# A decoder layer on one core: weight pieces behind the state, output statistics parted from additions, passage and opening reordered, last output tile in two halves

## The chip, the core and the metric

The kernel runs on one core of a Trainium2 chip. A core has a matrix engine (TensorE, PE in the profile; PEld is its loading of weights), a vector engine (VectorE, DVE), a scalar engine (ScalarE, ACT), a general engine (GpSimd, POOL) and one that issues transfers (SyncE, SP). Each walks its own list of instructions in order and waits on semaphores for the others. Tiles live in on-chip memory; PE writes into eight "banks". The metric is the time of one execution on the device, in microseconds (us).

## What is computed

One layer, post-norm, for x of 4 batches x 512 positions x 512 channels: a chunked linear attention with 16 heads, a cross-attention whose queries and keys both come from a context of 512 x 256 per batch, and a gated FFN of width 1536.

```python
q, k, v = (silu(x @ W) for W in (Wq, Wk, Wv))        # 16 heads of 32
# chunks of 128 positions, state S carried from chunk to chunk:
scores  = (q_c @ k_c.T) * D                            # D = exp(ld * distance), causal
o_c     = scores @ v_c + (q_c @ S) * q_decay
S       = chunk_decay * S + (k_c * k_decay).T @ v_c
gate    = (x @ Wg1) @ Wg2
o       = rmsnorm_per_head(o * sigmoid(gate)) * w
x1      = layernorm(x + o @ Wo)
# cross-attention
query, key = ctx @ xWq.T + bq, ctx @ xWk.T + bk
x2      = layernorm(x1 + softmax(query @ key.T) applied to x1)
# FFN, its three weights rounded to float8_e4m3
out     = layernorm(x2 + ((silu(x2 @ gate_w * gs) * (x2 @ up_w * us)) @ down_w) * ds)
```

## The kernel before

Matrix products are made in parts: a value is split into a high and a low half (`_hi`, `_lo`), and two or three products are added in a bank, so that a 512 x 512 product of 128 columns is twelve matmuls.

**Order.** Every engine walks one and the same hand-written list of stages and does its own share of each: `first_batch_start` (the opening), then a loop `Fori` over `heads(i, i+1) + outputs_and_values(i, i+1)` for batches 0 to 2, then `last_batch`, in which stages marked "X" of the cross-attention of batch 0 are woven in (called the passage below), then the FFN pipeline: for each batch i twelve inner tiles (L760, 16 matmuls each) and four down tiles (L773), with the cross-attention of batch i+1 put between inner tiles by the table `X_STAGES`. A stage that stands early in the list stands early on every engine.

**Attention stages**, per group g of 128 channels: "q" and "k" (L1283), "scores" (L1319), "probs" (DVE multiplies four banks by the decay, L1485), "state" (PE L1340, DVE L1495 and L1503), "values" (PE L1250 from probs, L1253 from the state), "gate" (L1349), "gated" (DVE og), "ss" (sums of squares on PE, L1358, then a power on POOL), "wide" and "heads_back" (the norm's factor spread over the heads, and multiplied in), "ot" (the transposed result), "k_turned" (PE L1303 turns k, after ACT's kn), "v" (L1294, four tiles a batch), "x" (L1269 turns the input), "g1" and "wo" (gate and output weights). "out" c adds PE's result to x on DVE (L1536), takes the statistics (L1539, L1541), and does the layernorm multiply of tile c-1 (L1448), whose `rstd` POOL makes (L1124, L1127); "end" does that of tile 3. SP stores the tiles behind it.

**Weight pieces.** The FFN weights are rounded to float8 in 36 pieces, nine a batch: "prep" (b, r). For one, SP loads `raw`, DVE makes two `magic` operations (L1461, L1464) and POOL one addition (L1096) and one subtraction (L1102). `raw` and `magic` have two slots each, so piece r+2 is loaded behind piece r.

**Opening.** ACT issues the loads of the decay factors (`ldb`, L1138; `ldp`, L1141) and makes decay masks (L1164), xt_hi (L1174), and qdec (L1149). SP issues x, the first 128 columns of wq and wk (L976; they land in the tiles wdn and wgu), wv (L978, in probs), and the rest. DVE makes xt_lo (L1470) and splits wq and wk (L1397, L1399).

**Passage and FFN entry.** Of the squares of the weights (24 pieces, in four quarters) POOL makes 4, ACT 14 and DVE 6; they feed a bound from which `finish_scales` works out the scale of each block of the down weights. ACT (L611) and DVE (L817) then scale six blocks each. PE's cross-attention stages are "ctx" (L696 turns the context `cn`, then ct_hi and ct_lo), "qk", "en" (energies, and in the same stage softmax's end and its division), "x1t", "at", "xm" (L681) and "x2t".

**Tail.** A down tile is multiplied by down_b (DVE L945), POOL adds x2 (L576), DVE takes the statistics (L936, L938), POOL makes rstd (L539, L542), DVE the layernorm (L930), and SP stores it.

## Time and profile before

| | before |
|---|---|
| median of three runs | 700.56 us (697.81 to 703.69) |
| profiled execution | 704.36 us |
| its span (first to last instruction) | 702.6 us |
| PE busy | 658.6 us (94%) |
| DVE busy | 402.5 us (57%) |
| POOL busy | 319.0 us (45%) |
| ACT busy | 223.4 us (32%) |

The profile is one execution. "Busy" is the time in which an engine ran instructions, so PE's share says how far the kernel is filled with matmuls. Beside it stands the granted clock of PE, as a share of 2.4 GHz: a busy PE at 0.50 does half the work in its time. A timeline row ends with how long its engine was idle ahead of it and which engine, tile and line ended that. The chain of waits is followed back from the last instruction.

### The profile page before, as it was taken

The numbers are of one execution on the slowest core, as the hardware profiler recorded it, in microseconds if no ns is written. First come the engines' busy times: TensorE is split into PE (matmuls) and PEld (weight loads), VectorE is DVE, ScalarE is ACT, GpSimd is POOL, SyncE is SP. The second block draws the span as 40 slices with busy tenths as digits, with TensorE's granted clock in tenths as the row PEclk, the third lists the DMA queues.
The fourth block names the chain that finished last, engine by engine and source line by source line (L and its number), as shares of the span: only waits on it lengthen the run. The fifth ranks groups of instructions, "written<-read, shape, count | busy, mean of one in ns | idle before, by whom it ended". The sixth has DMA issues, their size and how long they took to land.

```text
span 702.6 us, 11714 instructions
## 1 busy us (share of the span) xinstructions
PE 658.6 (94%) x4377; PEld 433.8 (62%) x4388; DVE 402.5 (57%) x723; ACT 223.4 (32%) x438; POOL 319.0 (45%) x326
## 2 busy tenths in 40 slices
PE   4999998999989998997898999999999999999994
PEld 3767786777867786775684556545564455644442
DVE  4656727664566636566786755367553675545423
ACT  6233430334124420244535541135311353103310
POOL 1967545557346644554553323343233432326324
PEclk9999999999999999797899999999999999999998
DMA  6403213321113205321004002020010100001001
GB/s 217 131 29 106 77 31 105 90 75 45 60 53 112 74 15 151 80 87 30 16 31 165 1 5 57 16 75 0 15 45 15 45 0 0 0 15 45 1 1 60
DMA packets 29390, 38.18 MB, mean 54 GB/s; under 512 B 8880, under 2 KB 13232, under 8 KB 29360
## 3 DMA queue, kind: packets, MB, share of 16 engines
q1 hardware_dynamic: 28640, 37.77, 17.7%
q8 instruction: 18, 0.29, 0.2%
q10 hardware_dynamic: 720, 0.01, 0.1%
q14 instruction: 12, 0.10, 0.0%
HBM read 29.39 MB, written 8.39 MB: 54 GB/s over the span
## 4 chain that ended last, share of the span: by engine, by line
PE 79%; DVE 8%; POOL 4%; issue 3%; DMA 2%; ACT 2%; DVEq 0%; SPq 0%; POOLq 0%; ACTq 0%
PE bank L760 22%; PE bank L773 11%; PE bank L1283 11%; PE bank L681 10%; PE bank L1294 6%; PE bank L696 3%; PE bank L1253 3%; PE bank L1250 3%; PE bank L1358 2%; PE bank L1319 2%; PE bank L1386 2%; DVE probs L1485 1%; DMA wdn<-in_L_attn_Wq_dram 1%; DMA raw<-in_L_ffn_gate_w_dram 1%; PE bank L1303 1%
## 5 line engine op out<-in xcount | busy, mean ns | idle before, releaser
L760 PE MATMUL bank<-x2t_hi,wgu 128*128 128x512 f16 x384 | 145.7, 380 | 3.2 <-DVE fu L924 2.9
L760 PE MATMUL bank<-x2t_lo,wgu 128*128 128x512 f16 x384 | 145.5, 379 | 0.0
L570 POOL TENSOR_TENSOR fu_lo<-fu,fu_hi 128x512 f16<-128x512 f32 x48 | 55.7, 1161 | 135.9 <-ACT fu_hi L639 135.7
L1096 POOL TENSOR_TENSOR raw<-raw,magic 128x512 f32<-128x512 f32 x36 | 46.1, 1281 | 100.5 <-DVE magic L1464 100.5
L773 PE MATMUL bank<-wdn,fu_lo 128*128 128x512 bf16 x192 | 72.8, 379 | 0.6
L645 ACT ACTIVATE th<-bank,tanh_scale 128x512 f32<-128x512 f32 x48 | 32.9, 686 | 114.6 <-PE bank L760 114.6
L773 PE MATMUL bank<-wdn,fu_hi 128*128 128x512 bf16 x181 | 68.6, 379 | 0.0
L760 PEld LDWEIGHTS bank<-x2t_hi,wgu 128*128 128x128 f16 x384 | 37.5, 98 | 49.6 <-issue 4.5
L760 PEld LDWEIGHTS bank<-x2t_lo,wgu 128*128 128x128 f16 x384 | 37.6, 98 | 41.7
L919 DVE SCALAR_TENSOR_TENSOR tu<-th,bank 128x512 f32<-128x512 f32 x48 | 32.9, 685 | 37.4 <-ACT th L645 37.2
L1119 POOL TENSOR_TENSOR rs<-ss_e,neg_half 128x16 f32<-128x16 f32 x16 | 47.0, 2941 | 8.4 <-DVE ss_e L1519 8.4
L924 DVE SCALAR_TENSOR_TENSOR fu<-bank,fuse_scale,tu 128x512 f32<-128x512 f32 x48 | 36.0, 751 | 15.4 <-PE bank L760 15.1
L1485 DVE TENSOR_TENSOR probs<-bank,decay 128x512 f32<-128x512 f32 x64 | 39.7, 681 | 4.6 <-PE bank L1319 3.6
L945 DVE TENSOR_TENSOR y<-bank,down_b 128x512 f32<-128x512 f32 x16 | 11.1, 691 | 52.0 <-issue 30.9
L539 POOL TENSOR_TENSOR ve<-mv,eps_tile 128x1 f32<-128x1 f32 x32 | 9.6, 301 | 63.5 <-DVE mv L938 49.5
L1250 PE MATMUL bank<-probs,v 128*32 128x128 f32 x512 | 26.9, 297 | 9.4 <-DVE probs L1485 6.1
L1190 ACT ACTIVATE qf<-bank 128x512 f32<-128x512 f32 x16 | 9.6, 597 | 81.7 <-PE bank L1283 81.5
L639 ACT ACTIVATE fu_hi<-fu 128x512 f16<-128x512 f32 x48 | 29.8, 622 | 10.0 <-DVE fu L924 10.0
L773 PEld LDWEIGHTS bank<-wdn,fu_hi 128*128 128x128 f16 x192 | 18.8, 98 | 22.4 <-issue 0.8
L1102 POOL TENSOR_TENSOR wgu<-raw,magic 128x512 f32 (+1 forms) x24 | 30.8, 1284 | 3.9 <-POOL raw L1096 3.4
L773 PEld LDWEIGHTS bank<-wdn,fu_lo 128*128 128x128 f16 x192 | 18.8, 98 | 21.7
L1283 PE MATMUL bank<-xt_hi,wq_hi 128*128 128x512 f32 x64 | 27.9, 436 | 4.3 <-DVE xt_lo L1470 4.3
(192 smaller groups left out, 1480.8 us busy)
## 6 DMA issues: line engine op xcount, KB each, us to landing
xy<-in_x_dram SPq DMA_DIRECT2D x32, 256.0 KB, 3.6
x_scratch<-xy SPq DMA_DIRECT2D x16, 256.0 KB, 3.2
x1n<-x_scratch SPq DMA_DIRECT2D x16, 256.0 KB, 2.7
out_dram<-y SPq DMA_DIRECT2D x16, 256.0 KB, 2.0
raw<-in_L_ffn_gate_w_dram SPq DMA_DIRECT2D x12, 256.0 KB, 2.9
raw<-in_L_ffn_up_w_dram SPq DMA_DIRECT2D x12, 256.0 KB, 2.7
raw<-in_L_ffn_down_w_dram SPq DMA_DIRECT2D x12, 256.0 KB, 2.6
cn<-in_ctx_dram SPq DMA_DIRECT2D x4, 512.0 KB, 4.4
```

The lines of the kernel that those rows point to most:

```text
L570: nc.gpsimd.tensor_tensor(fu_lo[:, f, :], fu[:, f % 2, :], fu_hi[:, f, :], ALU.subtract).then_inc(flo_done, 1)
L645: nc.scalar.activation(th[:, f % 2, :], bank[f % 2][:], ACT.Tanh, scale=tanh_scale[:, f:f + 1]).then_inc(th_done, 1)
L681: mm = nc.tensor.matmul(out_, a(k), bb(k), start=(k == 0 and q == 0), stop=(k == len(ks) - 1 and q == 2))
L760: mm = nc.tensor.matmul(bank[first_bank + f % 2][:], wgu[:, w, k, f * P:(f + 1) * P], xt[:, k, :], start=(k + q == 0), stop=(k == K - 1 an ...
L773: mm = nc.tensor.matmul(bank[4 + t % 2][:], fa[:, f, t * P:(t + 1) * P], wdn[:, f, :], start=(f + q == 0), stop=(f == FT - 1 and q == 1))
L924: nc.vector.scalar_tensor_tensor(out=fu[:, f % 2, :], in0=bank[2 + f % 2][:], scalar=fuse_scale[:, f:f + 1], in1=tu[:, f % 2, :], op0=ALU. ...
L1096: nc.gpsimd.tensor_tensor(piece, piece, magic[:, r % 2, :], ALU.add).then_inc(raw_added, 1)
L1119: nc.gpsimd.tensor_tensor(rs[:, g, :], ss_e[:, g, :], neg_half[:], ALU.pow).then_inc(rs_ready, 1)
L1250: mm = nc.tensor.matmul(bank[4][j * HD:(j + 1) * HD, span], v[:, c, cols], probs[:, c, j, :], start=(c == 0), stop=(c == 0), skip_group_ch ...
L1283: mm = nc.tensor.matmul(bank[n % 2][:], wt["w" + name][:, k, g * P:(g + 1) * P], xt[:, k, :], start=(k + i == 0), stop=(k == K - 1 and i = ...
L1294: mm = nc.tensor.matmul(bank[n % 2][:], xt[:, k, t * P:(t + 1) * P], wt["wv"][:, k, :], start=(k + i == 0), stop=(k == K - 1 and i == 2))
L1485: nc.vector.tensor_tensor(probs[:, :, j, :], bank[SC_BANK[j]][:].rearrange("p (c s) -> p c s", c=C), decay[:, g, j, :].unsqueeze(1).to_bro ...
```

## The change

- **Weight pieces.** prep(b, 0) leaves the end of the batch before (and the opening) and stands behind state(b, 0); SP loads piece 2 of a batch behind the store of the last layernorm tile.
- **out, stats, norm.** "out" is parted in three stages: addition, statistics, layernorm multiply. In the passage x2t 2 3 goes between the last addition and its statistics.
- **Opening.** The first pieces of wq and wk are issued on ACT's queue, ahead of ldb and ldp. SP waits for wk's before it issues wv. wv_hi is made by ACT, wv_lo by DVE and POOL, two blocks each. All four x tiles go ahead of the split of wq and wk; k_turned goes ahead of v 2.
- **Passage.** X qk goes ahead of the last ss, scores and probs; "soft" (reciprocal and division) is parted from "en"; prep 6, x1t and at move by a place or two; ACT makes all 20 of the squares that ACT and DVE shared.
- **FFN entry.** The down weights are scaled by DVE alone, one block behind each inner tile of batch 0. `X_STAGES` has ctx at inner tile 0.
- **Tail.** In the last batch statistics follow the multiply at once; the last tile is made in two halves of 256 columns in two banks, with DVE's addition in POOL's place.

```diff
                     st += [("q_decay",) + later, ("state", b, g)]
+                    if g == 0:
+                        st.append(("prep", b, 0))
...
-                        ("v", nb, 2), ("heads_back", b, g), ("ot", b, g), ("v", nb, 3), ("out", b, 0), ("prep", b, 8),
-                        ("out", b, 1), ("out", b, 2), ("prep", nb, 0), ("out", b, 3), ("end", b)]
+                        ("v", nb, 2), ("heads_back", b, g), ("ot", b, g), ("v", nb, 3), ("out", b, 0), ("stats", b, 0), ("prep", b, 8),
+                        ("out", b, 1), ("stats", b, 1), ("norm", b, 0), ("out", b, 2), ("stats", b, 2), ("norm", b, 1),
+                        ("out", b, 3), ("stats", b, 3), ("norm", b, 2), ("norm", b, 3)]
...
-                    ("ss", b, g - 1), ("X", "qk"), ("state", b, g), ("prep", b, 5), ("wide", b, g - 1), ("X", "en", 0, 1),
-                    ("heads_back", b, g - 1), ("values", b, g, 0), ("values", b, g, 1), ("ot", b, g - 1),
-                    ("values", b, g, 2), ("gate", b, g), ("values", b, g, 3), ("gated", b, g),
-                    ("X", "x1t", 0, 1), ("ss", b, g), ("X", "en", 2, 3), ("prep", b, 6), ("wide", b, g),
-                    ("X", "x1t", 2, 3), ("prep", b, 7), ("X", "at", 0, 1), ("heads_back", b, g), ("ot", b, g),
+                    ("X", "qk"), ("ss", b, g - 1), ("scores", b, g), ("probs", b, g), ("state", b, g), ("prep", b, 5),
+                    ("wide", b, g - 1), ("X", "en", 0, 1), ("heads_back", b, g - 1), ("values", b, g, 0),
+                    ("values", b, g, 1), ("X", "soft", 0, 1), ("ot", b, g - 1), ("values", b, g, 2), ("gate", b, g),
+                    ("values", b, g, 3), ("prep", b, 6), ("gated", b, g),
+                    ("X", "x1t", 0, 1), ("ss", b, g), ("X", "en", 2, 3), ("X", "soft", 2, 3), ("wide", b, g),
+                    ("prep", b, 7), ("X", "x1t", 2, 3), ("heads_back", b, g), ("ot", b, g), ("X", "at", 0, 1),
...
-            X_STAGES = [[], [("ctx",)], [("qk",)], [("en", 0, 1)], [("x1t", 0, 1)], [("en", 2, 3)], [("x1t", 2, 3)],
+            X_STAGES = [[("ctx",)], [], [("qk",)], [("en", 0, 1), ("soft", 0, 1)], [("x1t", 0, 1)],
+                        [("en", 2, 3), ("soft", 2, 3)], [("x1t", 2, 3)],
...
-                        for n in range(*share(SQ_ACT, SQ_DVE, st[1])):
+                        for n in range(*share(SQ_ACT, SQ, st[1])):
...
-                    for f in range(1, FT, 2):
-                        nc.vector.tensor_scalar(wdn[:, f, :], wdn[:, f, :], back[:, f:f + 1], None, ALU.mult
-                                                ).then_inc(wdn_done, 1)
...
+                    if i == 0:
+                        nc.vector.tensor_scalar(wdn[:, f, :], wdn[:, f, :], back[:, f:f + 1], None, ALU.mult
+                                                ).then_inc(wdn_done, 1)
...
+                    if last_tile(i, t):
+                        dve.wait_ge(x2k_ready, n)
+                        for h, cols in enumerate(HALVES):
+                            dve.wait_ge(dn_ps, n + h)
+                            nc.vector.tensor_tensor(y3[:, t, cols], bank[4 + t % 2 + h][:, cols], down_b[:, cols], ALU.mult
+                                                    ).then_inc(dn_done, 1)
+                            dve.wait_ge(dn_done, 2 + n + h)
+                            nc.vector.tensor_tensor(y3[:, t, cols], y3[:, t, cols], x2k[:, t, cols], ALU.add
+                                                    ).then_inc(y3_ready, 1)
+                            dve.wait_ge(y3_ready, n + h)
+                            nc.vector.bn_stats(bst4[:, h, :], y3[:, t, cols])
+                        dve.drain()
+                        nc.vector.bn_aggr(mv3[:, t, :], bst4[:]).then_inc(mv3_ready, 1)
+                        return
...
-                for w, dst, src in (("wq", wq_raw, wq), ("wk", wk_raw, wk)):
-                    sp.dma_start(dst[:, :, FIRST], src.rearrange("(k p) n -> p k n", p=P)[:, :, FIRST]
-                                  ).then_inc(wqk_loaded[w, "first"], 16)
+                sp.wait_ge(wqk_loaded["wk", "first"], 16)
                 sp.dma_start(wv_raw, wv.rearrange("(k p) n -> p k n", p=P)).then_inc(wv_loaded, 16)
...
+                    elif name == "norm":
+                        store_x1(b, a[0])
+                        if a[0] == C - 1 and not isinstance(b, int):
+                            load_raw(b + 1, 2)
...
+                        for w, dst, src in (("wq", wq_raw, wq), ("wk", wk_raw, wk)):
+                            act.dma_start(dst[:, :, FIRST], src.rearrange("(k p) n -> p k n", p=P)[:, :, FIRST]
+                                          ).then_inc(wqk_loaded[w, "first"], 16)
                         act.dma_start(ldb[:], ld.rearrange("(a h) -> a h", a=1).to_broadcast([P, H])
                                       ).then_inc(ldb_loaded, 16)
```

The order on DVE from the end of one batch, across the loop's branch, into the next one's group 0. Before (L1461 and L1464 are the weight piece, L1536 the addition, L1539 and L1541 the statistics, L1448 the layernorm multiply):

```order
L1461 TENSOR_SCALAR magic<-raw 128x512
L1464 TENSOR_SCALAR magic<-magic 128x512
L1536 TENSOR_TENSOR xy<-bank,xy 128x512
L1539 BN_STATS bst<-xy 128x6
L1541 BN_AGGR mv<-bst 128x2
L1448 TENSOR_SCALAR xy<-xy,mv,rstd 128x512 x2
L311 REGISTER_ALU
L311 COMPARE_AND_BRANCH
L1485 TENSOR_TENSOR probs<-bank,decay 128x4x128 x4
L1495 TENSOR_TENSOR state<-bank,head_rows 128x384
```

And after (L1491 and L1494 are the weight piece, L1566, L1571, L1573 and L1478 the addition, statistics and multiply):

```order
L1566 TENSOR_TENSOR xy<-bank,xy 128x512
L1571 BN_STATS bst<-xy 128x6
L1573 BN_AGGR mv<-bst 128x2
L1478 TENSOR_SCALAR xy<-xy,mv,rstd 128x512 x2
L319 REGISTER_ALU
L319 COMPARE_AND_BRANCH
L1515 TENSOR_TENSOR probs<-bank,decay 128x4x128 x4
L1525 TENSOR_TENSOR state<-bank,head_rows 128x384
L1533 SCALAR_TENSOR_TENSOR state<-state,qdec 128x128 x2
L1491 TENSOR_SCALAR magic<-raw 128x512
L1494 TENSOR_SCALAR magic<-magic 128x512
```

The two operations of the weight piece moved from ahead of the last tile's addition to behind the state of the next batch's group 0.

The opening on ACT, from its first transfer on. Before (ldb and ldp are the decay factors, decay the masks made from them):

```order
L1138 DMA ldb<-in_L_attn_log_decay_dram 128x16
L1141 DMA ldp<-in_L_attn_log_decay_dram 32x4x1 x4
L1164 ACT_TABLE_LOAD
L1164 ACTIVATE decay<-osq,ldb 128x128 x8
L1174 ACTIVATE xt_hi<-bank 128x4x128 x4
L1164 ACTIVATE decay<-osq,ldb 128x128 x8
L1147 ACTIVATE kdec_t<-ldb,ramp_p 128x16
L1149 ACTIVATE qdec<-qd,ldp 128x128 x4
```

And after (wdn holds the first columns of wq, wgu those of wk, probs holds wv):

```order
L1162 DMA wdn<-in_L_attn_Wq_dram 128x4x128
L1162 DMA wgu<-in_L_attn_Wk_dram 128x4x128
L1164 DMA ldb<-in_L_attn_log_decay_dram 128x16
L1167 DMA ldp<-in_L_attn_log_decay_dram 32x4x1 x4
L1193 ACT_TABLE_LOAD
L1193 ACTIVATE decay<-osq,ldb 128x128 x8
L1203 ACTIVATE xt_hi<-bank 128x4x128 x4
L1193 ACTIVATE decay<-osq,ldb 128x128 x8
L1173 ACTIVATE kdec_t<-ldb,ramp_p 128x16
L1175 ACTIVATE qdec<-qd,ldp 128x128 x4
L1180 ACTIVATE wv_hi<-probs 128x512 x4
```

Two weight pieces of 128 x 4 x 128 now stand ahead of ldb and ldp on this queue, and four casts of wv behind qdec.

The entry into the FFN on DVE, from the last steps of `finish_scales` on. Before (tu and fu are an inner tile's two operations):

```order
L811 TENSOR_SCALAR back<-sc 128x12
L813 RECIPROCAL sc<-back 128x12
L814 TENSOR_SCALAR sc<-sc 128x12
L815 TENSOR_TENSOR fuse_scale<-sc 128x12
L817 TENSOR_SCALAR wdn<-wdn,back 128x512 x6
L919 SCALAR_TENSOR_TENSOR tu<-th,bank 128x512
L924 SCALAR_TENSOR_TENSOR fu<-bank,fuse_scale,tu 128x512
L919 SCALAR_TENSOR_TENSOR tu<-th,bank 128x512
L924 SCALAR_TENSOR_TENSOR fu<-bank,fuse_scale,tu 128x512
L823 TENSOR_TENSOR ct_lo<-bank,ct_hi 128x512 x2
```

And after:

```order
L821 TENSOR_SCALAR back<-sc 128x12
L822 RECIPROCAL sc<-back 128x12
L823 TENSOR_SCALAR sc<-sc 128x12
L824 TENSOR_TENSOR fuse_scale<-sc 128x12
L920 SCALAR_TENSOR_TENSOR tu<-th,bank 128x512
L925 SCALAR_TENSOR_TENSOR fu<-bank,fuse_scale,tu 128x512
L929 TENSOR_SCALAR wdn<-wdn,back 128x512
L829 TENSOR_TENSOR ct_lo<-bank,ct_hi 128x512 x2
L920 SCALAR_TENSOR_TENSOR tu<-th,bank 128x512
L925 SCALAR_TENSOR_TENSOR fu<-bank,fuse_scale,tu 128x512
L929 TENSOR_SCALAR wdn<-wdn,back 128x512
```

Six scalings of wdn in a row ahead of the first inner tile became one behind each inner tile, and ct_lo moved from behind the second inner tile to behind the first.

## Rows read from the trace of the kernel before

**Rows 1.** Waits of PE: line, cause, us in total, times, longest us.

```profile
PE bank L1250 <- DVE probs L1485: 6.1, 3, 2.2
...
PE bank L1349 <- DVE og L1524: 2.4, 1, 2.4
PE bank L681 <- DVE ct_lo L823: 2.4, 2, 1.2
...
PE bank L1303 <- ACT kn L1207: 1.4, 1, 1.4
```

**Rows 2.** Timeline of DVE at a batch's end: start, duration, line, operation, [idle before].

```profile
117.64 1.23 DVE L1448 TENSOR_SCALAR xy<-xy,mv,rstd 128x512 f32<-128x512 f32 x1 [0.71 <-POOL rstd L1127]
```

**Rows 3.** Timeline of POOL at the same place.

```profile
115.37 1.27 POOL L1102 TENSOR_TENSOR wgu<-raw,magic 128x512 f32 x1 [0.19 <-POOL raw L1096]
```

**Rows 4.** The chain of waits: start, duration, what ran.

```profile
51.29 2.85 PE bank L1283 x12
...
118.81 2.45 DVE probs L1485 x4
...
129.12 2.85 PE bank L1283 x12
...
274.66 2.47 DVE probs L1485 x4
...
286.64 4.43 PE bank L1283 x12
...
386.03 3.47 PE bank L760 x16
```

**Rows 5.** Timeline of PE, first values of batches 0 and 1.

```profile
45.78 0.43 PE L1250 MATMUL bank<-probs,v 128*32 128x128 f32 x8 [0.89 <-DVE state L1503]
...
122.55 0.64 PE L1250 MATMUL bank<-probs,v 128*32 128x128 f32 x8 [0.81 <-DVE state L1503]
```

**Rows 6.** Windows: length, busy PE, PEld, DVE, ACT, POOL, PEclk, DMA share, GB/s.

```profile
279.64:289.88 10.24, 10.24 (x68) 8.18 (x65) 4.01 (x8) 2.15 (x6) 4.87 (x3) 0.50 0.40 70
324.01:334.25 10.24, 9.30 (x39) 7.61 (x40) 5.33 (x11) 3.91 (x8) 2.91 (x1) 0.50 0.10 26
```

**Rows 7.** Timeline of the opening, all engines.

```profile
3.15 0.65 SPq L976 DMA_DIRECT2D wgu<-in_L_attn_Wk_dram  x1
...
4.94 1.28 ACT L1164 ACT_TABLE_LOAD   x1 [4.94 <-DMA ldb<-in_L_attn_log_decay_dram]
...
8.59 2.01 ACT L1174 ACTIVATE xt_hi<-bank 128x512 fp32r<-128x512 f32 x4
...
11.79 0.43 DVE L1397 CAST wq_hi<-wdn 128x512 fp32r<-128x512 f32 x1 [1.32 <-DMA wdn<-in_L_attn_Wq_dram]
...
12.26 0.69 DVE L1399 TENSOR_TENSOR wq_lo<-wdn,wq_hi 128x512 fp32r<-128x512 f32 x1
...
14.20 0.80 PE L1283 MATMUL bank<-xt_hi,wq_hi 128*128 128x512 f32 x1 [4.32 <-DVE xt_lo L1470]
```

**Rows 8.** DMA issues: tile, queue, KB each, median us to landing.

```profile
cn<-in_ctx_dram SPq DMA_DIRECT2D x4, 512.0 KB, 4.4
...
wgu<-in_L_attn_Wk_dram SPq DMA_DIRECT2D x1, 256.0 KB, 9.5
```

**Rows 9.** Timeline of the FFN entry, SP's queue and PE.

```profile
371.60 0.43 SPq L507 DMA_DIRECT2D cn<-in_ctx_dram  x1
...
376.47 1.04 PE L696 MATMUL bank<-ident,cn 128*128 128x128 f32 x8
...
379.61 0.39 PE L760 MATMUL bank<-x2t_hi,wgu 128*128 128x512 f16 x1 [2.10 <-DVE fu L924]
```

**Rows 10.** Timeline of DVE at the tail.

```profile
693.59 0.69 DVE L945 TENSOR_TENSOR y<-bank,down_b 128x512 f32<-128x512 f32 x1 [3.20 <-issue]
...
698.27 0.18 DVE L938 BATCH_NORM_AGGREGATE mv<-bst 128x2 f32<-128x6 f32 x1
...
699.59 0.55 DVE L930 TENSOR_SCALAR y<-y,mv,rstd 128x512 f32<-128x512 f32 x1 [0.71 <-POOL rstd L542]
```

More of the change, by code:

```diff
@@ L67 @@
 QKV_USES = C + 2 * G
+V_LO = K // 2
 def f32v(ap):
@@ L604, in x_stage @@
                         act.wait_ge(prep_done, 1 + B * PREP)
-                        for n in range(*share(SQ_ACT, SQ_DVE, st[1])):
+                        for n in range(*share(SQ_ACT, SQ, st[1])):
                             dst, w = sq_piece(n)
                             nc.scalar.activation(dst, w, ACT.Square).then_inc(sq_act, 1)
-                    elif st[0] == "scales":
-                        act.wait_ge(back_done, 1)
-                        for f in range(0, FT, 2):
-                            nc.scalar.activation(wdn[:, f, :], wdn[:, f, :], ACT.Identity, scale=back[:, f:f + 1]
-                                                 ).then_inc(wdn_done, 1)
                     elif st[0] == "ctx":
@@ L768, in down_tile @@
                     pe.wait_ge(dn_done, i * C + t + 1)
-                    for f in range(FT):
-                        if t == 0 and f >= FT - 2:
-                            pe.wait_ge(flo_done, 2 + i * FT + f + 1)
-                        for q, fa in enumerate((fu_hi, fu_lo)):
-                            mm = nc.tensor.matmul(bank[4 + t % 2][:], fa[:, f, t * P:(t + 1) * P], wdn[:, f, :],
-                                                  start=(f + q == 0), stop=(f == FT - 1 and q == 1))
-                    mm.then_inc(dn_ps, 1)
+                    for h, cols in enumerate(HALVES if last_tile(i, t) else (slice(0, D),)):
+                        for f in range(FT):
+                            if t == 0 and f >= FT - 2:
+                                pe.wait_ge(flo_done, 2 + i * FT + f + 1)
+                            for q, fa in enumerate((fu_hi, fu_lo)):
+                                mm = nc.tensor.matmul(bank[4 + t % 2 + h][:, cols], fa[:, f, t * P:(t + 1) * P],
+                                                      wdn[:, f, cols], start=(f + q == 0),
+                                                      stop=(f == FT - 1 and q == 1))
+                        mm.then_inc(dn_ps, 1)
                 return x_stage, inner_tile, down_tile
@@ L862, in x_stage @@
                         finish_scales()
-                    elif st[0] == "squares":
-                        dve.wait_ge(og_done, 1 + B * G)
-                        dve.wait_ge(prep_done, 1 + B * PREP)
-                        for n in range(*share(SQ_DVE, SQ, st[1])):
-                            dst, w = sq_piece(n)
-                            nc.vector.tensor_tensor(dst, w, w, ALU.mult).then_inc(sq_dve, 1)
                     elif st[0] == "ctx":
@@ L883, in x_stage @@
                                                     ).then_inc(nmax_ready, 1)
+                    elif st[0] == "soft":
                         for m in st[1:]:
@@ L1028, in stage @@
                                 load_y(b, t)
-                    elif name == "out" and a[0] >= 1:
-                        store_x1(b, a[0] - 1)
-                    elif name == "end":
-                        store_x1(b, C - 1)
+                    elif name == "norm":
+                        store_x1(b, a[0])
+                        if a[0] == C - 1 and not isinstance(b, int):
+                            load_raw(b + 1, 2)
                 run_loads(sp, stage, *sync_phase2(sp))
@@ L1055, in set_up @@
                     elif part == 3:
-                        for k in range(K):
+                        for k in range(1, K, 2):
                             pool.wait_ge(wvo_hi_done, k + 1)
@@ L1151, in set_up @@
                         mm.then_inc(tables_done, 1)
+                        act.wait_ge(wv_loaded, 16)
+                        for k in range(K):
+                            nc.scalar.activation(w_hi["wv"][:, k, :], wv_raw[:, k, :], ACT.Copy).then_inc(wvo_hi_done, 1)
                 def stage(name, b, *a):
@@ L1541, in stage @@
                         nc.vector.bn_aggr(mv[:, c, :], bst[:]).then_inc(mv_ready, 1)
-                        if c >= 1:
-                            x1(b, c - 1)
-                    elif name == "end":
-                        x1(b, C - 1)
+                    elif name == "norm":
+                        x1(b, a[0])
                 run(dve, stage, *vector_phase2(dve))
```

78 lines of the change are left out of this document (47 added, 31 removed), and 3 rows, old and new, of the table g.

## The prediction

> **What bounds the kernel now.** I read the page first: TensorE (PE) is busy for 94% of the span, DVE 57%, POOL 45%, ACT 32%. The kernel can only get shorter where PE stands idle, or where its clock is below full. So I read the waits of PE next, for what it stood for [rows 1], then the timelines at those places [rows 2, 3, 5, 7, 9, 10], the chain of waits for what a wait costs further on [rows 4], and the windows for the granted clock [rows 6]. The reader should see two losses. First, PE waits at a few places only: up to its first q matmul at 14.20 [rows 7], at each of the three changes from one batch to the next (6.1 us in all for "probs" [rows 1], and some 0.8 each for the "state" behind them [rows 5]), in the passage (the last attention batch with the first cross-attention woven in), at the entry into the FFN, and after the last matmul. Second, behind some of these waits the granted clock is 0.50, that is 1.2 of 2.4 GHz, for 10.24 us each at 279.64 and 324.01 [rows 6]; some falls elsewhere are shorter.
>
> All sums below are made against the profiled execution: 704.36 us, of which the span is 702.6. It lies 0.5% above the median of the three runs (700.56).
>
> **Batch changes, three times: -7.8 us.** Today DVE ends a batch with the rounding of weight piece 0 of the next batch, and POOL does its two operations on it; the second runs from 115.37 to 116.64 [rows 3]. POOL's "rstd" for the last layernorm tile stands behind it, so DVE's norm 3 waits 0.71 us, starts at 117.64 and takes 1.23 [rows 2]. Only then come the probs of the new batch, at 118.81, 2.45 us long [rows 4], and PE waits 2.0 us for them (6.1 over 3) and 0.81 for the state behind them [rows 1, 5]. The change takes the piece out: behind state(b,0), where PE has its probs and state. Without POOL's two operations ahead of it rstd follows its aggregation at once, and DVE reaches norm 3 earlier too, since its own rounding of the piece is gone. By my walk norm 3 then ends about 3 us earlier, ahead of PE's scores, and the probs start with these; a wait of about 0.15 us is left. Gain per change (6.1 / 3 + 0.81) - 0.15 = 2.7; 3 x 2.7 = 8.1, rounded down to 7.8 for the two moved DVE operations, which now stand ahead of "gated". Bounds: nothing (case E below) and 3 x 2.84 = 8.5.
>
> **The clock behind them: -6.4 us.** From PE's first values behind such a wait to the q of the next group it takes 122.55 to 129.12 = 6.57 us in batch 1; in batch 0, where PE waits 0.89 at the same place and no fall follows, 45.78 to 51.29 = 5.51 [rows 4, 5]. So a short fall costs 1.06. In batch 3 the fall lasts 10.24 us [rows 6]: from probs to q 274.66 to 286.64 = 11.98 against 118.81 to 129.12 = 10.31, and the twelve q matmuls take 4.43 instead of 2.85 [rows 4]; so 1.67 + 1.58 = 3.25 more, 4.31 in all. 1.06 + 1.06 + 4.31 = 6.4. Batch 0 says that a wait of 0.89 need not bring a fall; with 0.15 left I take the whole. Bounds 0 and 6.4.
>
> **Opening: +2.5 us.** The first pieces of wq and wk now go out on ACT's queue, ahead of the decay factors ldb. Today these land at 4.94 and release ACT's table load, masks and xt_hi, which ends at 10.60: 5.66 us from ldb [rows 7]. wq and wk, behind four x tiles on SP's queue, land late: wk is issued at 3.15 and takes 9.5, so 12.64 [rows 7, 8]. The wq work on DVE (11.79 to 12.95) stands between the two halves of xt_lo, and q starts at 14.20 after a wait of 4.32 for xt_lo [rows 7]. After the change ldb queues behind 512 KB. It can't land before about 6 (4.94 plus two more issues of 0.4 to 0.7) and hardly after 12.7, when the same transfers have ended today. I take 10.5, nearer to the late end, since the two pieces took more than 9 us today. Then 10.5 + 5.66 + one xt_lo (0.69, the price of the like subtraction) + the wq cast and subtraction 1.16 [rows 7] + 0.1 = 18.1, 3.9 later than 14.20. Each us of ldb is a us of the kernel. Against it stands PE's 1.4 us wait for kn [rows 1], gone since the turned k now goes ahead of v 2. Net +2.5; at the ends of ldb -2 and +4.7. The wv work divided over ACT, DVE and POOL is hidden behind 24 q and k matmuls; without that cover it would cost the difference of 1 to 2 us.
>
> The Trainium skill, page "DMA: Bandwidth & Descriptors", section "Issuing engines are not separate DMA queues", speaks against this edit: transfers started by different engines end on the same 16 DMA engines and interleave, so another engine saves issue time only. By it ldb lands with the rest at about 12.7, the opening costs +4.7 and the sum would be 691; that is an estimate from the page's rule, and no row of before shows the two queues with large transfers on both.
>
> **Passage: -3 us.** PE waits 2.4 us for og [rows 1] and runs 10.24 us from 324.01 at 0.50, 9.30 of them busy [rows 6]. By batch 3 (4.31 us for a fall of 10.24) the clock alone costs up to 4.3 here. The change moves qk ahead of the last scores, parts the softmax's end ("soft") from its start, and gives all squares to ACT, which is idle. Walking each engine through the new list I find today's waits gone, and new ones of some 2 us each ahead of heads_back and ss, where PE now meets ss's answer (POOL's power) sooner than it is there. So the waits come out about even, and the gain is most of the clock: -3. Bounds: +2 if the new waits come on top of the old falls, -5.5 if waits and falls are both gone.
>
> **FFN entry: +3.2 us.** Context tile 1 now follows inner tile 0 instead of 1. Its load is issued on SP at 371.60, behind the stores of x1, and takes 4.4 in the median [rows 8, 9], so it lands at about 376.1, hardly ahead of 376.47, when PE turns it today behind two inner tiles [rows 9]. An inner tile takes 3.47 [rows 4]; with one tile fewer ahead of it PE gets there that much earlier and stands for about 3.3. Today PE stands 2.10 behind the context, for fu [rows 9], because ACT scales six down weights before its first tanh; this wait goes, since the weights are now scaled on DVE, one behind each inner tile, twelve in all, and down tile 0 needs the last one only behind two xm stages. So the tile (3.47) comes behind the context where 2.10 of waiting stood: +1.35. A wait of that length may bring a fall as behind the batch changes; I add 1.8 (between the short fall's 1.06 and the long one's 4.31, nearer the short). Bounds +1.35 and +5.5.
>
> **FFN, batches 1 and 2: -0.9 us.** PE waits 1.2 twice for ct_lo [rows 1]. One stage earlier, ct_lo on DVE stands behind the last norm of the tail; I find 0.77 left: 2 x 0.43.
>
> **Tail: -3.2 us.** From DVE's last y (693.59) to the end of the last norm (699.59 + 0.55) it is 6.55 us, with POOL's addition and its rstd for tile 2 in the chain [rows 10]. In two halves with DVE's own addition the second half needs three operations on 256 columns, each between half of the multiply's 0.69 and all of it; I take 0.38, near the half. Then come, as today from the aggregation at 698.27, 1.87 to the norm's end [rows 10]. 1.14 + 1.87 + 0.3 of gaps = 3.3. At 0.69 each, and with up to 0.5 for twice as many matmuls of half the width, it would be 4.7. Bounds -3.4 and -1.8.
>
> **Sum.** -7.8 - 6.4 + 2.5 - 3 + 3.2 - 0.9 - 3.2 = -15.6; 704.36 - 15.6 = 688.8, say **689 us**, 1.6% under the median.
>
> **The rivals.**
> A, the forecast (0.55): 684 to 693.5.
> B, the waits move instead of going (0.22): in the passage +2 instead of -3, a long fall at the FFN entry (+5.5 instead of 3.2), short falls stay behind two batch changes (2.1). 689 + 5 + 2.3 + 2.1 = 698.4 if all of it comes, about 696 without one of the last two. For it: my walk finds waits of 2 us there, as long as those that have falls behind them today. Against it: the waits that have the long falls are not touched by it.
> C, ldb lands early (0.15): it lands near 6 and the opening comes out at -2 instead of +2.5: 689 - 4.5 = 684.5. For it: today ldb needs 4.9 us beside four x tiles. Against: two pieces are ahead of it on its own queue.
> E, the change doesn't do what it says (0.05): the probs are held by something else behind norm 3, such as the scores or DVE's own order, and -7.8 - 6.4 falls away: 689 + 14.2 = 703. Against it: PE's scores are ready before the norm starts.
> D, slower (0.03): ldb comes so late that the opening eats everything. Its place is ACT's queue, its price one for one; against the median it decides from 689 + 11.6 = 700.6 on, that is with ldb landing at about 22. No row shows 512 KB taking so long.
>
> By the skill's rule named above, ldb at 12.7 belongs into A (691).
>
> **How the numbers follow.** A change of 1% (693.6 and 707.6 around the median) is about what a measurement of this kernel can tell from none. A and C lie below 693.6: 0.55 + 0.15 = 0.70. B and E lie between the two: 0.22 + 0.05 = 0.27. D has the 0.03 above. The time named is A's. The range 682 to 697 takes in A, C and the better half of B, and leaves E, D and the rest of B outside, some 0.2.
>
> **What would show it.** Right: probs of batches 1 to 3 released by the scores, no PE wait of 2 us there, and a clock of 1.00 behind them; ldb landing at 10 to 11 and the first q at about 18; a wait of 3 us of PE for the context load at the FFN entry; 3.3 us from the last y to the last norm. Wrong: a first q behind 20 or ahead of 16; falls of the clock behind waits under 1 us, or at places where none is today; POOL's piece 0 in front of the second q_decay so that values of group 1 wait.

## The result

| | before | after |
|---|---|---|
| median of the runs (4 each, one more of before than above) | 701.49 us | 680.19 us |
| lowest to highest | 697.81 to 703.69 | 678.14 to 681.48 |
| profiled execution | 704.36 us | 680.26 us |
| its span | 702.6 us | 678.5 us |
| PE busy | 658.6 us (94%) | 646.9 us (95%) |

The ratio is 0.9699 with a 95% interval of 0.9649 to 0.9748: the change makes the kernel 3.0% faster. The forecast was 689 us (-1.6%), with a range of 682 to 697, so the sign is right and the time lies 1.8 us below the range: the gain is almost twice the one forecast. The mechanism of the batch changes held; two terms of the sum, the opening and the passage, were mis-sized.

Where it came from is read from the start of the same matmuls in both traces. These rows are from the timeline of PE: in each the first matmul of the state of group 1 of batch 0 (behind the opening), of batch 3 (behind the third batch change), and of the inner tiles 0 and 4, counted from 0 (the FFN entry lies between them). The count at a row's end is of the window asked, not of the whole stage. First before, then after.

```profile
54.07 0.33 PE L1340 MATMUL bank<-v,kn 128*32 128x32 f32 x15
...
291.01 0.39 PE L1340 MATMUL bank<-v,kn 128*32 128x32 f32 x23
...
369.56 0.39 PE L760 MATMUL bank<-x2t_hi,wgu 128*128 128x512 f16 x1 [0.33 <-DVE x2t_lo L825]
...
390.71 0.39 PE L760 MATMUL bank<-x2t_hi,wgu 128*128 128x512 f16 x1
```

```profile
52.26 0.33 PE L1369 MATMUL bank<-v,kn 128*32 128x32 f32 x16
...
274.14 0.35 PE L1369 MATMUL bank<-v,kn 128*32 128x32 f32 x18
...
346.66 0.38 PE L768 MATMUL bank<-x2t_hi,wgu 128*128 128x512 f16 x1
...
370.80 0.39 PE L768 MATMUL bank<-x2t_hi,wgu 128*128 128x512 f16 x1
```

| stretch (us, after less before) | lead at its end | its part | forecast |
|---|---|---|---|
| opening | -1.8 | -1.8 | +2.5 |
| three batch changes, waits and clock | -16.9 | -15.1 | -14.2 |
| passage | -22.9 | -6.0 | -3.0 |
| FFN entry | -19.9 | +3.0 | +3.2 |
| FFN, batches 1 and 2 | -20.9 | -1.0 | -0.9 |
| tail (to the span's end) | -24.1 | -3.2 | -3.2 |

(The lead behind the FFN's batches comes from the last batch's first inner tile, 630.20 before and 609.30 after.) Four of the six terms fall within 1 us. The opening is off by 4.3 and the passage by 3.0. The table adds up to 24.1 us, the distance of two profiled executions; the medians lie 21.3 apart. The profiled execution of before stands 2.9 us above its median, with a mean granted clock of 0.973, where 17 of the 20 other executions of that kernel beside these experiments have 0.976 to 0.985. So some of the clock's share below presumably belongs to that execution and not to the change.

The waits of PE after (columns as in [rows 1]; the wait for probs is gone from the list, and the waits of some 2 us that the walk through the passage had found ahead of ss, L1387, and heads_back, L1400, came, three of them):

```profile
PE bank L1312 <- DVE wq_lo L1428: 5.9, 1, 5.9
...
PE bank L704 <- DMA cn<-in_ctx_dram: 3.4, 1, 3.4
PE bank L1387 <- ACT osq L1226: 2.2, 1, 2.2
PE bank L1400 <- ACT osq L1249: 2.2, 1, 2.2
PE bank L1400 <- DVE state L1533: 2.0, 1, 2.0
PE bank L689 <- DVE ct_lo L829: 1.4, 2, 0.7
PE bank L1279 <- DVE state L1533: 1.1, 4, 0.4
```

The first batch change after, from the timeline of DVE; these rows answer [rows 2] and the 118.81 of [rows 4]. Norm 3 still waits 0.71 for rstd, but it ends before the scores are there, and these now release the probs (at 188.30 and 262.21, behind the other two changes, they do too):

```profile
113.32 0.55 DVE L1478 TENSOR_SCALAR xy<-xy,mv,rstd 128x512 f32<-128x512 f32 x1 [0.71 <-POOL rstd L1150]
114.40 2.48 DVE L1515 TENSOR_TENSOR probs<-bank,decay 128x512 f32<-128x512 f32 x4 [0.53 <-PE bank L1348]
```

And the windows after, ahead of PE's last matmul, in which the granted clock is 0.50, the first in the passage, the second behind the wait for cn; nothing answers the first line of [rows 6] any more:

```profile
317.24:320.65 3.41, 3.41 (x17) 3.31 (x16) 2.71 (x5) 1.95 (x5) 1.86 (x2) 0.50 0.02 5
...
354.79:358.20 3.41, 3.41 (x10) 1.21 (x9) 1.29 (x2) 0.85 (x3) 0.00 (x0) 0.50 0.98 362
```

### The profile page after: what moved, and what is told of

The parts are those of the page before. It is cut to its first block, busy times and chain, and to the rows that moved or that the text cites. A ratio compares the mean times of both kernels' runs of the same rounds, so it can differ in the third digit from the quotient of the medians.

```text
span 678.5 us, 11758 instructions
## 1 busy us (share of the span) xinstructions
PE 646.9 (95%) x4401; PEld 428.3 (63%) x4412; DVE 396.4 (58%) x725; ACT 224.5 (33%) x442; POOL 315.2 (46%) x323
## 4 chain that ended last, share of the span: by engine, by line
PE 87%; DVE 6%; ACT 2%; issue 2%; DMA 1%; POOL 1%; ACTq 0%; DVEq 0%; POOLq 0%; SPq 0%
PE bank L768 22%; PE bank L1312 12%; PE bank L782 12%; PE bank L689 10%; PE bank L1415 6%; PE bank L1323 6%; PE bank L704 3%; PE bank L1348 3%; PE bank L1279 2%; PE bank L1282 2%; PE bank L1387 2%; DVE probs L1515 2%; PE bank L1358 1%; PE bank L1332 1%; PE bank L1400 1%
## 5 line engine op out<-in xcount | busy, mean ns | idle before, releaser
L782 PE MATMUL bank<-wdn,fu_lo 128*128 128x512 bf16 (+1 forms) x204 | 73.5, 367 | 0.6
L782 PE MATMUL bank<-wdn,fu_hi 128*128 128x512 bf16 (+1 forms) x193 | 69.3, 366 | 0.0
L925 DVE SCALAR_TENSOR_TENSOR fu<-bank,fuse_scale,tu 128x512 f32<-128x512 f32 x48 | 36.0, 751 | 15.6 <-PE bank L768 15.3
L782 PEld LDWEIGHTS bank<-wdn,fu_hi 128*128 128x128 f16 x204 | 19.9, 98 | 21.4 <-issue 0.8
L782 PEld LDWEIGHTS bank<-wdn,fu_lo 128*128 128x128 f16 x204 | 19.9, 98 | 20.6
L689 PE MATMUL bank<-att_hi,x1t_hi 128*128 128x512 f32 x64 | 27.0, 422 | 0.0
```

Source lines behind the costliest of these rows:

```text
L689: mm = nc.tensor.matmul(out_, a(k), bb(k), start=(k == 0 and q == 0), stop=(k == len(ks) - 1 and q == 2))
L782: mm = nc.tensor.matmul(bank[4 + t % 2 + h][:, cols], fa[:, f, t * P:(t + 1) * P], wdn[:, f, cols], start=(f + q == 0), stop=(f == FT - 1 ...
L925: nc.vector.scalar_tensor_tensor(out=fu[:, f % 2, :], in0=bank[2 + f % 2][:], scalar=fuse_scale[:, f:f + 1], in1=tu[:, f % 2, :], op0=ALU. ...
```

## The experiments

All but the second start from the changed kernel. Where one profile is read, its own spans and rows are compared; medians stand where there were several rounds. The kernel before, run beside them, stood at 700.91 and 702.48 us (medians of nine) and at 697.40 and 697.98 (one run each), so a difference of 3 us between single runs of two kernels shows little; there the stretches of the profiles are what is compared.

### The batch changes: the weight piece

**The piece put back (e1).** In the opening, too, it stands where it stood, ahead of v 3, and its loads with it.

```diff
-                    if g == 0:
-                        st.append(("prep", b, 0))
...
-                        ("out", b, 3), ("stats", b, 3), ("norm", b, 2), ("norm", b, 3)]
+                        ("prep", nb, 0), ("out", b, 3), ("stats", b, 3), ("norm", b, 2), ("norm", b, 3)]
```

> The changed kernel with one part undone: weight piece 0 goes back ahead of the last addition of the batch before (and of v 3 in the opening), its loads with it. Theory (the batch changes are the largest gain, 3.9, 4.0 and 7.2 us from waits and clock): the waits for probs and state come back, 2.0 and 0.8 us at each of the three changes, the granted clock falls to 0.50 behind them, and the kernel takes 12 to 16 us more than the changed one, 692 to 697. Rival (parting statistics from additions gave the gain, not the piece): the probs still start with the scores, less than 4 us are lost, 680 to 684.

Measured: 694.21 us (690.18 to 695.34), ratio to before 0.9900 (0.9863 to 0.9937). 14.0 us of the 21 are gone. The waits for probs of before are back, and the clock falls behind all three changes, for 3.4, 3.4 and 6.8 us (3.4, 3.4 and 10.2 before; a window of its first fall):

```profile
PE bank L1274 <- DVE probs L1510: 6.0, 3, 2.1
```

```profile
123.23:126.65 3.42, 3.42 (x26) 1.97 (x19) 0.55 (x1) 0.60 (x1) 0.00 (x0) 0.50 0.00 0
```

**The piece moved, in the kernel before (e2).** It leaves the opening as well.

```diff
                     st += [("q_decay",) + later, ("state", b, g)]
+                    if g == 0:
+                        st.append(("prep", b, 0))
...
-                        ("out", b, 1), ("out", b, 2), ("prep", nb, 0), ("out", b, 3), ("end", b)]
+                        ("out", b, 1), ("out", b, 2), ("out", b, 3), ("end", b)]
```

> The kernel before with this part alone: weight piece 0 behind the state. Theory: the three changes lose their waits and their clock falls without any other part, -13 to -15 us, so 686 to 689. Rival (the parted statistics are needed too): DVE's norm 3 still stands behind other work, a wait of 1 us or more stays and the gain is under 8 us, above 692.

Measured: 686.85 us (685.20 to 686.97), ratio 0.9795 (0.9749 to 0.9841). The move alone gives 14.1 us, and no wait for probs is left, with "out" not parted. So undoing and doing this one part agree (14.0 and 14.1): it is two thirds of the gain, and parting the statistics was not needed for it. In the profile, e2's stretch of the three batch changes takes 221.8 us, as in the changed kernel (221.9), against 236.9 before. The first state matmuls of groups 0 and 1 of batch 0 and of group 1 of batch 3 in e2:

```profile
40.46 0.33 PE L1345 MATMUL bank<-v,kn 128*32 128x32 f32 x16
...
52.51 0.29 PE L1345 MATMUL bank<-v,kn 128*32 128x32 f32 x10
...
274.31 0.39 PE L1345 MATMUL bank<-v,kn 128*32 128x32 f32 x23
```

From group 0 to group 1 of batch 0 it is 12.05 us here and 12.87 before: the piece's leaving the opening is worth 0.8 of the 14.1.

### The opening: which queue

**Transfers as before (e3).** wq and wk on SP's queue behind x, ldb first on ACT's; the new order of the splits stays.

```diff
-                sp.wait_ge(wqk_loaded["wk", "first"], 16)
+                for w, dst, src in (("wq", wq_raw, wq), ("wk", wk_raw, wk)):
+                    sp.dma_start(dst[:, :, FIRST], src.rearrange("(k p) n -> p k n", p=P)[:, :, FIRST]
+                                  ).then_inc(wqk_loaded[w, "first"], 16)
...
-                        for w, dst, src in (("wq", wq_raw, wq), ("wk", wk_raw, wk)):
-                            act.dma_start(dst[:, :, FIRST], src.rearrange("(k p) n -> p k n", p=P)[:, :, FIRST]
-                                          ).then_inc(wqk_loaded[w, "first"], 16)
```

> The changed kernel with the opening's transfers as before: the first pieces of wq and wk on SP's queue behind x, ldb first on ACT's, no wait of SP. The reordered splits stay. Theory (the gain of the opening, 1.8 us, comes from k_turned and the order on DVE, and the queue costs what ldb lands later): ldb lands at about 4.9, wq at 11.8, the first q starts at about 13.0 instead of 15.39, 2 to 2.5 us faster than the changed kernel. Rival (the queue on ACT is the gain): wq lands so late that q starts at 15 or later.

**ldb first on ACT's queue, the pieces behind it (e4).** The two lines that issue ldb go ahead of the loop over wq and wk.

> The changed kernel with ldb ahead of the two weight pieces on ACT's queue, all else the same. Theory (each us of ldb is a us of the first q): ldb lands near 4.9 instead of 7.44, q starts at 12.5 to 13 and the kernel is 2.5 us faster, about 677.5. Rival (the queues share the engines, as the Trainium skill's page on DMA says, so the pieces of wq then land as much later): q starts at 14.5 or later, and under 1 us is gained.

**No wait of SP (e5).** The line `sp.wait_ge(wqk_loaded["wk", "first"], 16)` is taken out.

> The changed kernel without SP's wait for wk's first piece, so that wv (1 MB) and the rest of wq and wk are issued right behind x. Theory (the two queues move side by side, and ldb's landing at 7.44 hangs on what else is on the engines): ldb then lands later, at 9 to 11 as I had forecast, and the first q starts 1.5 to 3 us later than 15.39. Rival (ldb waits only for the two pieces ahead of it on its own queue): it lands within 0.7 of 7.44 and q starts where it does now.

Two rows of each timeline, ACT's table load (released by ldb) and the first q: of the changed kernel, of e3, of e4 and of e5.

```profile
7.44 1.28 ACT L1193 ACT_TABLE_LOAD   x1 [7.44 <-DMA ldb<-in_L_attn_log_decay_dram]
...
15.39 0.77 PE L1312 MATMUL bank<-xt_hi,wq_hi 128*128 128x512 f32 x1 [5.88 <-DVE wq_lo L1428]
```

```profile
4.78 1.28 ACT L1192 ACT_TABLE_LOAD   x1 [4.78 <-DMA ldb<-in_L_attn_log_decay_dram]
...
13.01 0.76 PE L1311 MATMUL bank<-xt_hi,wq_hi 128*128 128x512 f32 x1 [2.87 <-DVE wq_lo L1427]
```

```profile
5.94 1.28 ACT L1193 ACT_TABLE_LOAD   x1 [5.94 <-DMA ldb<-in_L_attn_log_decay_dram]
...
13.88 0.76 PE L1312 MATMUL bank<-xt_hi,wq_hi 128*128 128x512 f32 x1 [3.36 <-DVE wq_lo L1428]
```

```profile
7.40 1.28 ACT L1192 ACT_TABLE_LOAD   x1 [7.40 <-DMA ldb<-in_L_attn_log_decay_dram]
...
15.34 0.77 PE L1311 MATMUL bank<-xt_hi,wq_hi 128*128 128x512 f32 x1 [5.87 <-DVE wq_lo L1427]
```

In all four q comes 7.9 to 8.2 us behind ldb, so the chain from ldb to q is right, and so is its price of one us each. (In e3 the last step is wq's own landing: DVE waits 0.20 for it ahead of the split at 11.71, so an earlier ldb would bring nothing there.) e3 gave 676.28 us in one run, e4 676.45 us in the median (676.13 to 677.51): 3.9 and 3.7 us less than the changed kernel's 680.19. Of these, 2.4 and 1.5 stand at the first q. Another 1.7 stands at the FFN entry, which takes 22.4 and 22.5 us from inner tile 0 to 4 in these two and 24.1 in the changed kernel's profile; the edits don't touch it, and the falls of the clock lie at other places there (see e11). e4 is between the two theories: q at 13.88 is later than the 12.5 to 13 I expected, since ldb itself lands at 5.94, behind its own issue by 5.1, with the pieces behind it. In e5 the theory fell: with wv and the rest issued right behind x, ldb lands at 7.40 and q starts at 15.34, as in the changed kernel. What SP issues behind x does not hold ldb up; what is ahead of it on its own queue does.

The DMA issues say the same of wk's piece, first behind x on SP's queue (e3), then beside x on ACT's (the changed kernel), in us from issue to landing:

```profile
wgu<-in_L_attn_Wk_dram SPq DMA_DIRECT2D x1, 256.0 KB, 9.4
```

```profile
wgu<-in_L_attn_Wk_dram ACTq DMA_DIRECT2D x1, 256.0 KB, 5.1
```

### The passage: which move

The passage is measured from the first state matmul of batch 3's group 1 to the first inner tile: 78.6 us before, 72.5 after, and 72.5 to 73.8 in the other runs with the new order.

**The old order (e8).** scores, probs, ss ahead of qk; soft right behind en; prep 6, x1t 2 3 and at 0 1 where they were.

```diff
-                    ("X", "qk"), ("ss", b, g - 1), ("scores", b, g), ("probs", b, g), ("state", b, g), ("prep", b, 5),
-                    ("wide", b, g - 1), ("X", "en", 0, 1), ("heads_back", b, g - 1), ("values", b, g, 0),
...
+                    ("scores", b, g), ("probs", b, g), ("ss", b, g - 1), ("X", "qk"), ("state", b, g), ("prep", b, 5), ("wide", b, g - 1), ("X", "en", 0, 1), ("X", "soft", 0, 1),
+                    ("heads_back", b, g - 1), ("values", b, g, 0), ("values", b, g, 1), ("ot", b, g - 1),
...
```

> The changed kernel with the passage's order as before: scores, probs and ss ahead of qk, the softmax's end right behind the energies, prep 6, x1t 2 3 and at 0 1 where they were (ACT keeps all squares). Theory (the passage's gain of 6 us is a shorter stay at 0.50, the waits are only moved): the waits of before come back (1.2 ahead of the energies, 2.4 for og, 2.3 for ot_lo), the clock stays at 0.50 for 13 us or more there, and the kernel is 4 to 6 us slower than the changed one, 684 to 686. Rival (the clock was already saved by the batch changes ahead of it): the waits add up to the same as now and under 2 us are lost, 680 to 682.

Measured: 685.43 us (682.85 to 686.79), ratio 0.9752 (0.9717 to 0.9787), 5.2 us more than the changed kernel. The passage takes 77.2 us. The waits of before are back (og 2.4, ot_lo 2.3, qk_lo 1.2), and the clock is at 0.50 for 10.2 us in it, less than the 13 I expected, against 3.4 in the changed kernel.

**The old order with qk ahead (e10).** As e8, but with `("X", "qk"), ("ss", b, g - 1), ("scores", b, g), ("probs", b, g)` as in the change.

> The changed kernel with the passage's order as before but for one move: qk stays ahead of ss, scores and probs. Theory (the long fall follows the wait of 2.4 for og, which is late because DVE does the softmax's end ahead of it): the 1.2 us wait goes, the one for og and that for ot_lo stay, and the clock is at 0.50 for 10 us in the passage; the time to the FFN's first matmul is 3 us or more longer than in the changed kernel. Rival (qk is what counts): no wait for og, at most 3.4 us at 0.50, within 1.5 us of the changed kernel there.

Measured: 686.49 us in one run, the passage 78.0 us. The wait for qk_lo is gone and one of 2.0 for the state has come; og (2.6) and ot_lo (2.3) stay, and the clock is at 0.50 for 6.8 and 3.4 us. By this one run, moving qk alone gives nothing.

**Soft 0 1 put back (e11).** `("X", "soft", 0, 1)` from behind values 1 to right behind `("X", "en", 0, 1)`.

> The changed kernel with one stage moved back: the first softmax's end (soft 0 1) stands right behind its energies again, ahead of heads_back, so that DVE makes og of group 2 only behind it. Theory (this is the move that takes the 2.4 us wait for og away, and with it most of the passage's gain): PE waits 2 us or more for og again, and the passage, from the state of group 0 to the FFN's first matmul, takes 75 us or more instead of 72.5. Rival (what counts is the second half of the list: soft 2 3, x1t, at and prep 6): a wait for og under 1 us, and 72.5 to 73.8 as in the runs with the new order.

Measured: 679.83 us in one run, the passage 75.2 us. The wait for og is back, and the long fall with it:

```profile
PE bank L1378 <- DVE og L1554: 2.6, 1, 2.6
```

```profile
308.18:318.42 10.24, 9.75 (x44) 8.18 (x37) 6.62 (x15) 4.97 (x11) 5.45 (x3) 0.50 0.09 26
```

So by one profile each this move is worth 2.7 us of the passage, and the second half of the list (x1t 2 3, at 0 1, prep 6) about as much again (75.2 to 78.0). The whole kernel, though, was no slower than the changed one in this run. Its opening, which is the same, was 1.4 us shorter (the state of group 1 in batch 0 at 50.93 instead of 52.26), and its FFN entry 1.7 us shorter: PE waits 1.6 instead of 3.4 for the context load. That is not because PE comes later. The load follows PE: it is issued 2.7 us behind the start of inner tile 0 in both, as in the other runs with this entry. The wait is 1.6 to 2.0 where a fall of 3.4 us lies in inner tile 0 (e1, e4, e5, e9, e11), since PE then loses in the tile what it would have waited behind it, and 3.3 to 3.4 where none lies there (the changed kernel, e3, e8, e10). The two rows are of e4, whose passage takes 72.5 us, and of e8, whose passage takes 77.2: the later PE waits longer.

```profile
351.52 0.43 PE L704 MATMUL bank<-ident,cn 128*128 128x128 f32 x2 [1.68 <-DMA cn<-in_ctx_dram]
```

```profile
357.21 0.47 PE L703 MATMUL bank<-ident,cn 128*128 128x128 f32 x1 [3.28 <-DMA cn<-in_ctx_dram]
```

### FFN entry and tail

**The context's turn behind inner tile 1 (e6).**

```diff
-            X_STAGES = [[("ctx",)], [], [("qk",)], [("en", 0, 1), ("soft", 0, 1)], [("x1t", 0, 1)],
+            X_STAGES = [[], [("ctx",)], [("qk",)], [("en", 0, 1), ("soft", 0, 1)], [("x1t", 0, 1)],
```

> The changed kernel with the turn of context tile 1 back behind inner tile 1. Theory (PE stands 3.35 us for a context load that is issued behind the last store of x1, and inner tile 1, 3.45 us, covers it): the wait goes, no fall follows it, and the kernel is 3 to 5 us faster than the changed one. Rival (something else is late at the same place, the scales on DVE and so fu): a wait of about 2 us for fu takes its place and under 1.5 us are gained.

Measured: 676.96 us in one run. The wait for cn is gone and none for fu took its place; from inner tile 0 to 4 it is 20.6 us instead of 24.1 (22.5 in e4 and e9, whose fall lies in inner tile 0, as here). In batches 1 and 2, PE waits 1.2 for ct_lo again instead of 0.7, which takes 1.0 back. So moving ctx ahead pays in the later batches and costs at the entry, where the load is late.

**The last tile in one piece (e9).** `HALVES` becomes one slice of 512 columns.

> The changed kernel with the last output tile in one piece of 512 columns (its addition stays on DVE). Theory (halves save the first half's three operations, 0.38 each, behind the last matmul): from the last matmul to the last norm 1 to 1.2 us more. Rival (48 matmuls of half the width cost as much as they save): within 0.4 us.

Measured: from the end of PE's last matmul to the end of the span 6.8 us, 5.9 in the changed kernel: halves save 0.9. From inner tile 4 of batch 0 to the last matmul both take the same (301.8 and 301.9), so the 48 narrower matmuls cost nothing that shows. That leaves 2.3 of the tail's 3.2 for DVE's own addition and the earlier statistics, which no run tests apart. The kernel's time, 678.76 us in one run, can't show 0.9.

### A version that beats both

**e3's transfers, and the load of context 1 issued in the passage (b1).** Beside e3's edit:

```diff
+                    elif st == ("X", "squares", 0):
+                        next_ctx()
...
-                    load_ctx(1)
...
-                return first_loads, later_loads, loop
+                return first_loads, later_loads, loop, lambda: load_ctx(1)
```

> The changed kernel with two edits: the opening's transfers as before (ldb first on ACT's queue, wq and wk on SP's behind x), and the load of context 1 issued in the passage, ahead of the squares, instead of behind the last store of x1. Theory: -2.2 from the opening, -3.35 from the wait at the FFN entry and -1.6 if no fall follows it, together 673 to 675. Rival (the early load of 512 KB delays the stores and loads of the passage, or a wait for fu takes its place): 676 to 678.

Measured: 672.97 us (672.76 to 673.74), ratio to before 0.9583 (0.9559 to 0.9607). Neither a wait for cn nor one for fu at the entry is among the waits of PE, and inner tile 0 to 4 takes 18.9 us. Against the changed kernel's 0.9699 that is another 1.2%.

## Why the prediction was wrong in size

The two profiles lie 8.5 us further apart than the 15.6 forecast: 4.3 of these in the opening, 3.0 in the passage, 0.9 at the batch changes.

**Batch changes and clock: right.** With the piece gone from ahead of it, norm 3 ends at 113.87 instead of 118.87, of which 1.8 is the lead from the opening; the 3.2 left compare with the 3 of the walk. The probs start with the scores, and the falls go. Over the three changes the waits go from 8.5 to 0.8 us, 7.8 less as forecast, and 7.3 is left for the clock, where 6.4 was forecast; together 15.1 for 14.2. In e1 the same stretch loses 12.7, with a third fall of 6.8 us instead of 10.2. Case E is out. Whether POOL's two operations or DVE's two held norm 3 up more, no run parts.

**Opening: the step that failed is "I take 10.5, nearer to the late end, since the two pieces took more than 9 us today".** ldb landed at 7.44 (6.99 to 7.49 in the seven profiles with these transfers), inside the bounds but near the early one. The 9.5 us of [rows 8] were not the price of the pieces: they were spent behind four x tiles on the same queue. On a queue of their own beside x the pieces took 4.1 and 5.1. The late bound of 12.7 rested on the same reading. The first q came at 15.39 instead of 18.1 (the way from ldb to q was 0.35 longer than summed), and with it one of the prediction's signs of being wrong, a first q ahead of 16.

That is 2.7 of the 4.3. The first state matmuls of group 0, before and after, part the rest:

```profile
41.20 0.40 PE L1340 MATMUL bank<-v,kn 128*32 128x32 f32 x24
```

```profile
40.22 0.38 PE L1369 MATMUL bank<-v,kn 128*32 128x32 f32 x21
```

From there to group 1 it is 12.04 us instead of 12.87. e2, with the opening's old order, has this too (12.05) and e1 has not (13.21): it is the weight piece, which left the opening, and its wait for the state with it (0.89 [rows 5], now 0.37). The prediction put this term, 0.8, at nothing. From the last of the 24 q and k matmuls to group 0 it is 1.6 us less, where 1.4 was forecast for the turned k; e2 has nothing of it. The 24 matmuls themselves take 8.0 us instead of 8.6, but 7.1 to 7.9 in six other runs with the same opening order on PE (e5, e6, e8 to e11), so these 0.6 are not shown to be the edit's.

The rule of the Trainium skill, "DMA: Bandwidth & Descriptors", section "Issuing engines are not separate DMA queues", that another engine saves issue time only, would have put ldb at 12.7 by the prediction's estimate. Here the measurement differs: another queue moved wk's landing from 12.64 to 6.4 us, far more than an issue. The share of the 16 engines that was busy in the first 10 us, 0.39 before and 0.55 after, fits: they were not full. These are the first 10 us of both, the share stands ahead of the last number (before, then after):

```profile
0.00:10.00 10.00, 4.43 (x16) 2.87 (x16) 1.53 (x10) 5.05 (x12) 1.72 (x12) 1.00 0.39 119
```

```profile
0.00:10.00 10.00, 4.44 (x16) 2.86 (x16) 0.72 (x8) 2.54 (x6) 1.72 (x12) 1.00 0.55 158
```

**And yet the edit was a loss.** I had it right that ldb behind 512 KB costs one for one. e3 has the opening's order without the queue and q 2.4 us earlier. What paid in the opening was xt_lo ahead of wq's split (1.2 us at q in e3), the turned k ahead of v 2 (1.6), and the piece that left it (0.8).

**Passage: right mechanism, the term too small.** The waits were mostly moved, as the walk said: 7.7 us in all before (og, ot_lo, qk_lo and small ones), 7.1 after. The gain is the clock: 13.7 us at 0.50 in the passage before, 3.4 after. Two waits of before, and the short fall, which begins 1.9 us behind the end of the first of them (the long fall is in [rows 6]):

```profile
PE bank L1386 <- DVE ot_lo L1529: 2.3, 1, 2.3
...
PE bank L681 <- DVE qk_lo L828: 1.2, 1, 1.2
```

```profile
344.49:347.90 3.41, 3.41 (x10) 2.63 (x9) 1.96 (x5) 0.55 (x2) 3.11 (x4) 0.50 0.00 0
```

Less its waits, the passage takes 65.5 us in the three profiles with 3.4 us at 0.50 (the changed kernel, e4, e9), 66.4 to 67.4 with 6.8 (e1, e3, e5, e6, b1), 68.7 to 69.6 with 10.2 (e8, e10, e11) and 70.9 to 71.0 with 13.7 (before, e2). So 10.2 us less at 0.50 gave 5.4 us here, about half of them, where batch 3's price (4.31 for 10.24 us) makes 4.3; the other 0.6 of the 6.0 comes from the waits. The term failed where it priced one fall only, the long one at up to 4.3, and took 3 of it without a row for the cut; the short fall at 344.49 has no price in it (twelve matmuls of 4.60 us there before, 2.95 after). e11 and e10 add what I had not seen: of the moves tried alone, the one that pays is the softmax's end, parted from the energies so that DVE makes og first.

**FFN entry, FFN and tail: right**, each within 0.2 us: a wait of 3.35 for cn (3.3 forecast), 0.69 for ct_lo (0.77), 3.30 us from the last half's multiply to the last norm (3.3). At the entry the size is partly luck: the 1.8 added for a fall came in this execution (24.1 us against 21.2 before), but in six other runs with the same entry (e1, e3, e4, e5, e9, e11) it takes 22.4 to 22.8, 1.2 to 1.6 more than before, about the 1.35 of the sum without that fall, and in e8 and e10 25.3. The three operations of a half cost 0.42 to 0.43 each instead of 0.38. The rows of DVE's tail after, which answer [rows 10]:

```profile
672.70 0.42 DVE L952 TENSOR_TENSOR y<-bank,down_b 128x256 f32<-128x256 f32 x1 [0.43 <-PE bank L782]
673.16 0.43 DVE L955 TENSOR_TENSOR y<-y,x2k 128x256 f32<-128x256 f32 x1
673.62 0.43 DVE L958 BATCH_NORM_STATS2 bst<-y 128x6 f32<-128x256 f32 x1
...
675.45 0.55 DVE L934 TENSOR_SCALAR y<-y,mv,rstd 128x512 f32<-128x512 f32 x1 [0.71 <-POOL rstd L555]
```

**The range.** Its low end is ldb and the passage's clock, two terms with nothing in common, both at their good ends (689 - 4.5 - 2.5 = 682). None of the cases was that pair: case C, the fastest, had only ldb go well (684.5). Both went that way, the passage 0.5 past its bound, and the batch changes gave 0.9 more.

## What to carry to other kernels

A stage that one engine does early for later (here a weight piece) is worth moving when its second engine makes something that a third waits for; look at what stands behind it on each of them, and count the slower clock behind the wait, which was nearly as much as the wait itself (7.3 beside 7.8 us here). The time from issue to landing of a transfer is its place in the queue and its price together: before it is used as a price, take off what is ahead of it. Where a stage is moved ahead, its transfer has to be issued earlier too, ahead of the late stores on its queue, as in the last version.

## What was not expected of the hardware

Two queues in the opening moved side by side: beside 1 MB of x on SP's queue, 512 KB on ACT's landed by 6.4 us, and x's last tile at 8.4 instead of 8.7. A small transfer in front was not free either: with ldb (8 KB) ahead of it, in e4, wk's piece took 7.7 us instead of 5.1, and x's last tile came at 9.4.

Not every wait brought a fall of the clock, and not of one length: behind the batch changes' 2.0 and 0.8 us it was 3.4 us in two and 10.2 in the third before (6.8 in e1); in the changed kernel the waits of 2.0, 2.2 and 2.2 in the passage have one fall of 3.4 behind them, in e5, with the same order, one of 6.8 (and the third wait is 0.4). What decides between these is not shown by these runs.
